# Stage borders of a long kernel: next stage's loads, tables and first tiles moved into the stage before

## The chip, the cores and the metric

The kernel runs on one core of a Trainium2 chip. Five engine programs, PE (matmuls), DVE (vector), ACT (activations), POOL (elementwise) and SP (DMA issue), run side by side and order themselves by semaphores. The metric is the device time of one execution in microseconds.

## The reference, cut to what matters

```python
xn = _layernorm(x)                                       # x: 16 batches, 512 x 128
s = _L0_attn_ref(xn, ...)                                # two causal 32-tap convolutions, gated by each other
x = x + s * _silu(_L0_ffn_ref(xn, ...))                  # two layers, below
xn = _layernorm(x)
s = _L1_attn_ref(xn, ...)                                # 16 heads of 8, full softmax over 512 positions
x = x + s * _silu(_L1_ffn_ref(xn, ...))                  # soft mixture of experts
...
def _layer(x, wqkv, qs, ksc, wo, lg, lb, w1, b1, w2, b2):
    q, k, v = jnp.split(shift_token(x) @ wqkv, 3, axis=-1)
    q, k = rotary_xpos(l2norm(q) * qs, l2norm(k) * ksc)
    x = x + local_attention(q, k, v) @ wo                # windows of 64 and the window before
    h = shift_token(x)
    h = (h - mu) / jnp.sqrt(var + 1e-05) * lg + lb
    a, g = jnp.split(h @ w1 + b1, 2, axis=-1)
    return x + (a * jax.nn.gelu(g, approximate=False)) @ w2 + b2
```

## The kernel before, in words

Each stage is a class with one function for each engine, which writes that engine's instructions in their final order; there is no scheduler. The stages are Norm (0 to 90 us), Conv (to about 150), Mix (to 199), Local and Ffn of layer 0 (to 789 and 954), Local and Ffn of layer 1 (to about 1534 and 1698), Experts (to 2198) and Full (to the end).

Between two stages every engine waits in `stage.over(lane)` for the last result of the stage. Then SP issues the next stage's weight loads, and the first instructions wait for those.

**Norm.** One batch at a time, 16 batches. DVE takes the statistics (L141, L145), for four batches at once the reciprocal root (L88 to L96), normalises (L157) and adds a bias to the projected tile (L171). PE transposes and projects, ACT copies the transposed tile three times (L209, L216, L217).

**Local.** 64 tiles `u` of 128 positions. Loop `i` runs from -11 to 66, and each engine does in step `i` the stages of several tiles: PE projects queries and keys of tile `i` + 11 into PSUM banks 0 and 1 (L492), ACT squares them (L583, L592), DVE multiplies them with rotary tables (L622, L630: "swing" and "cross"), POOL adds the halves (L471), and for each four tiles computes 1/norm in 14 small operations (L442 to L453) and multiplies with it (L464). In a later step POOL divides the probabilities (L435). The first 11 steps only fill this pipeline (the warm-up); until DVE has read both banks of a tile, PE can't project the next one. `tables` (L609, L612) multiplies the rotary tables with the scales once in a layer. Mix ends with 16 stores of its result that ACT issues (L346).

**Ffn.** 16 batches. PE transposes the residual (`norm`, L104 from R), DVE computes statistics, root and normalised tile, PE transposes back (`back`, L104 from f_hn), ACT scales and shifts it (`put`, L779), PE multiplies with the gate half (L755), with the down weights of the batch before (L761) and with the other half (L767); `norm` and `back` use one PSUM bank. One matmul of 512 columns shows as two instructions.

**Experts** takes 16 steps of about 28 us. **Full** first makes bf16 parts of queries and keys (`heads`, L1453, then POOL L1346 to L1356 and ACT L1577, L1582), writes them to DRAM and reads them back as 72 rows of a [96, 3, 16, 512] tile, whose 32 upper rows DVE zeroes first (`blank`, L1653, L1654); three further rows hold ones and the maxima. Then 64 maxima of batch 0 (L1471, L1676), and the main loop, which begins with the first L1486.

## Time and profile before

| | us |
|---|---|
| median of 3 runs (lowest, highest) | 3175.76 (3173.25, 3178.57) |
| profiled execution, its own time | 3177.57 |
| its span | 3175.8 |
| PE busy | 2821.0 (89%) |
| DVE busy | 2359.4 (74%) |
| ACT busy | 1791.7 (56%) |
| POOL busy | 1356.3 (43%) |

Busy time is an average over stages with different limits: 89% of PE says little of a single border. The mean granted TensorE clock was 0.953 of full speed.

### The profile page before, as it was taken

Reading aid. Unit: us, or ns where it says so; the run is one execution under the profiler, and the core shown is the slowest. Engines: PE = TensorE matmul, PEld = TensorE weight load, DVE = VectorE, ACT = ScalarE, POOL = GpSimd, SP = SyncE. Lnnn points to the kernel's source line nnn. Section 1 sums busy time; section 2 is a strip of 40 time slices with the busy share of each in tenths; the row PEclk is TensorE's granted clock in tenths of the full one; section 3 lists DMA queues with packets and bytes.
Section 4 is the critical chain, followed back from the end, with each engine's and each line's share of the span. In section 5 each row is a group of like instructions: output and inputs, shape, how many; then the busy total and the mean of one; then the engine's idle time right before and its main releaser. Section 6 shows DMA issues by size and latency. Waiting matters only on the chain.

```text
span 3175.8 us, 55691 instructions
## 1 busy us (share of the span) xinstructions
PE 2821.0 (89%) x20844; PEld 1525.1 (48%) x20844; DVE 2359.4 (74%) x5007; ACT 1791.7 (56%) x4719; POOL 1356.3 (43%) x1356
## 2 busy tenths in 40 slices
PE   4867999997895999998794899997599999999998
PEld 3734666664442666665442566664133333333332
DVE  8537898974876898985685666653788888888882
ACT  3325777764322776776222666652077677676776
POOL 0018989882006998895000111110234443434332
PEclk8878999999997999999997999998599999999999
DMA  6520111111000111111001111100443343424330
GB/s 148 142 74 15 34 30 31 34 27 31 1 0 21 36 25 36 28 33 37 7 1 53 37 37 31 41 17 24 122 110 102 102 113 88 120 80 119 96 83 15
DMA packets 165820, 173.55 MB, mean 55 GB/s; under 512 B 22123, under 2 KB 153365, under 8 KB 161045
## 3 DMA queue, kind: packets, MB, share of 16 engines
q1 hardware_dynamic: 156958, 162.66, 19.4%
q10 hardware_dynamic: 8592, 7.31, 0.7%
q8 instruction: 166, 2.72, 0.4%
q14 instruction: 104, 0.85, 0.1%
HBM read 85.27 MB, written 55.31 MB: 44 GB/s over the span
## 4 chain that ended last, share of the span: by engine, by line
PE 76%; DVE 10%; ACT 7%; issue 3%; DMA 2%; POOL 1%; SPq 1%; POOLq 0%; ACTq 0%; DVEq 0%
PE ps L1496 8%; PE ps L492 7%; PE ps L1486 7%; PE ps L104 7%; PE ps L1471 7%; PE ps L526 4%; PE ps L512 4%; PE ps L544 4%; PE ps L504 3%; PE ps L483 3%; PE ps L755 3%; PE ps L761 3%; PE ps L767 3%; ACT l_pm L566 2%; PE ps L926 2%
## 5 line engine op out<-in xcount | busy, mean ns | idle before, releaser
L1676 DVE TENSOR_REDUCE h_mx<-ps 128x1 f32<-128x512 f32 x1024 | 647.8, 683 | 87.6 <-PE ps L1471 87.2
L1601 ACT ACTIVATE h_pt<-ps 128x512 f32<-128x512 f32 x1024 | 548.9, 601 | 210.3 <-PE ps L1486 208.8
L566 ACT ACTIVATE l_pm<-ps,l_nmx 128x128 f32<-128x128 f32 x1024 | 360.5, 378 | 206.2 <-DVE l_nmx L639 206.2
L1471 PE MATMUL ps<-h_ks,h_qs 96*128 96x512 bf16 x1024 | 396.6, 389 | 29.5 <-DMA h_ks<-in_ones 23.9
L1486 PE MATMUL ps<-h_qs,h_ks 96*128 96x512 bf16 x1024 | 386.8, 383 | 2.9 <-ACT h_pt L1601 2.6
L471 POOL TENSOR_TENSOR l_t<-l_t 128x1024 f32<-128x1024 f32 x128 | 302.4, 2362 | 62.6 <-DVE l_t L630 62.6
L492 PE MATMUL ps<-l_wq,R 128*128 128x512 f32 x512 | 266.1, 646 | 68.4 <-DVE l_t L630 45.3
L435 POOL TENSOR_TENSOR l_pm<-l_pm,l_rc 128x1024 f32<-128x1024 f32 x128 | 243.1, 1899 | 133.8 <-DVE l_rc L655 132.4
L1496 PE MATMUL ps<-h_pt,h_va 128*32 128x512 f32 x2048 | 272.5, 604 | 0.0
L464 POOL TENSOR_TENSOR l_t<-l_t,l_inv 128x1024 f32<-128x1024 f32 x128 | 243.7, 1904 | 0.0
L1486 PEld LDWEIGHTS ps<-h_qs,h_ks 96*128 96x128 bf16 x1024 | 98.5, 97 | 283.1 <-ACT h_pt L1601 182.1
L622 DVE TENSOR_TENSOR l_t<-ps,l_tc 128x512 f32<-128x512 f32 x256 | 171.3, 669 | 84.8 <-PE ps L492 84.0
L566 ACT ACTIVATION_READ_ACCUMULATOR l_pm<-ps,l_nmx 128x1 f32 x1024 | 222.3, 217 | 0.0
L492 PEld LDWEIGHTS ps<-l_wq,R 128*128 128x128 f32 x512 | 102.0, 204 | 213.6 <-issue 148.9
L639 DVE TENSOR_REDUCE l_nmx<-ps 128x4 f32<-128x512 f32 x256 | 164.0, 682 | 39.9 <-PE ps L526 37.3
L903 POOL TENSOR_TENSOR e_eb<-e_eb,e_rb 128x2048 f32<-128x2048 f32 x16 | 57.6, 3602 | 297.2 <-DVE e_rb L1184 297.2
L1471 PEld LDWEIGHTS ps<-h_ks,h_qs 96*128 96x128 bf16 x1024 | 100.7, 98 | 160.3 <-DVE h_mx L1676 66.5
L630 DVE TENSOR_TENSOR l_t<-ps,l_ts 128x512 f32<-128x512 f32 x256 | 174.3, 681 | 0.7
L504 PEld LDWEIGHTS ps<-ident_s,l_pm 128*128 128x128 f32 x1024 | 118.6, 141 | 104.1 <-issue 69.9
L504 PE MATMUL ps<-ident_s,l_pm 128*128 128x128 f32 x1024 | 138.1, 275 | 33.6 <-ACT l_vt L578 24.8
L428 POOL MEMSET l_kt<- 128x512 f32 x2 | 1.1, 528 | 373.2 <-DVE m_s L352 194.8
L678 DVE TENSOR_REDUCE l_ss<-l_sq 128x16 f32<-128x1024 f32 x128 | 154.5, 1207 | 0.0
(215 smaller groups left out, 5890.4 us busy)
## 6 DMA issues: line engine op xcount, KB each, us to landing
qk_scratch<-h_part SPq DMA_DIRECT2D x96, 384.0 KB, 3.5
h_qs<-qk_scratch SPq DMA_DIRECT2D x16, 1152.0 KB
h_ks<-qk_scratch SPq DMA_DIRECT2D x16, 1152.0 KB
c_w<-in_taps SPq DMA_DIRECT2D x16, 1024.0 KB, 7.6
l_vs<-l_vt SPq DMA_DIRECT2D x32, 512.0 KB, 5.7
l_vs<-l_vt SPq DMA_DIRECT2D x32, 384.0 KB, 3.7
a_xin<-in_x SPq DMA_DIRECT2D x16, 256.0 KB, 5.5
s_scratch<-m_s ACTq DMA_DIRECT2D x16, 256.0 KB, 5.8
```

The source lines that it names most:

```text
L104: ins_ = pe.e.transpose(out[:, 128 * c:128 * c + 128], ins(c), ident)
L435: g.e.tensor_tensor(self.PM[:, k], self.PM[:, k], bc(self.rc[:, k, :], (2, 128)), ALU.mult).then_inc(s["scaled"], 1)
L464: g.e.tensor_tensor(t, t, bc(self.inv[:, b % 2, 16 * c:16 * c + 16], (2, 64)), ALU.mult).then_inc(s["unit"], 1)
L471: g.e.tensor_tensor(t, t, self.T2[:, u % 2, :], ALU.add).then_inc(s["mixed"], 1)
L492: ins = pe.e.matmul(ps[:, h, :], R[:, b, c * 128:c * 128 + 128], WQ[:, h * 512:h * 512 + 512], start=True, stop=True)
L504: ins = pe.e.transpose(ps[:, 6 + half, 128 * w_:128 * w_ + 128], self.PM[:, k, 4 * half + w_, :], self.ident)
L566: ins = a.e.activation(self.PM[:, k, w8, :], ps[:, 4 + half, 128 * (w8 % 4):128 * (w8 % 4) + 128], ACT.Exp, bias=self.nmx[:, k, w8:w8 + 1] ...
L1471: pe.e.matmul(ps[:, at % 3, :], QS[0:KR, k, h, 128 * qt:128 * qt + 128], KS[0:KR, k, h, :], start=True, stop=True).then_inc(self.seen, 1)
L1486: pe.e.matmul(ps[:, 3 + at % 3, :], KS[0:KR, k, h, 128 * kt:128 * kt + 128], QS[0:KR, k, h, :], start=True, stop=True).then_inc(self.weigh ...
L1496: ins = pe.e.matmul(ps[32 * j:32 * j + 32, 7, :], self.VA[:, k, at:at + 32], self.PT[:, key % 2, j, n, :], start=(kt == 0), stop=(kt == 3) ...
L1601: a.e.activation(self.PT[:, key % 2, j, n, :], ps[:, 3 + at % 3, :], ACT.Exp, scale=1.0 / math.sqrt(8.0)).then_inc(self.exp, 1)
L1676: v.e.tensor_reduce(mx[:, b % 2, u:u + 1], ps[:, at % 3, :], AX, ALU.max, negate=True).then_inc(self.maxed, 1)
```

## The change

In Norm the normalising moves from DVE to ACT, with a `shift` of minus mean times root for each four batches (in the program after, L202 is the new activation, L162 the old L171).

```diff
-        def norm(b):
-            q, j = b // 4, b % 4
-            v.settle()
-            v.wait_ge(self.turned, b - 1)
-            for c in range(NT):
-                ins = v.e.tensor_scalar(xn[:, b % 2, c, :], xin[:, b % 8, c, :], mv[:, q % 2, j, c, 0:1],
-                                        self.rs[:, q % 2, 4 * j + c:4 * j + c + 1], ALU.subtract, ALU.mult)
-            ins.then_inc(self.normed, 1)
...
+        def norm(b):
+            q, j = b // 4, b % 4
+            a.wait_ge(self.scales, q + 1)
+            a.wait_ge(self.turned, b - 1)
+            for c in range(NT):
+                at = 4 * j + c
+                ins = a.e.activation(self.xn[:, b % 2, c, :], self.xin[:, b % 8, c, :], ACT.Identity,
+                                     bias=self.shift[:, q % 2, at:at + 1], scale=self.rs[:, q % 2, at:at + 1])
```
The tiles of both Local and both Ffn stages now lie in one `Shared` object, so that SP fetches the weights of layer 0's Local when Conv is over, Local 1's during Ffn 0, each Ffn's during its Local. Local 0's `tables` runs in step 5 of Mix, Local 1's in step 8 of Ffn 0. No common wait stands between these stages; the first two projections wait for what they read. In the warm-up odd tiles use PSUM banks 4 and 5.

```diff
+        bank, old = self.banks(u), u if u >= self.AHEAD else u - 1
+        self.weights(pe)
+        self.given(pe, b)
+        if u == 0 and self.layer:
+            pe.wait_ge(self.fs["normed"], NB * self.layer)
+        if u == 1 and self.layer:
+            pe.wait_ge(self.fs["hid"], 3 * NB * self.layer)
+        if u == 1 and self.layer == 0:
+            self.mix.over(pe)
+        if u >= 2 or self.layer:
+            pe.wait_ge(s["sq"], 2 * (o + old))
+            pe.wait_ge(s["swung"], 2 * (o + old))
+            pe.wait_ge(s["crossed"], 2 * (o + old))
+        for h in range(2):
+            ins = pe.e.matmul(self.k.ps[:, bank + h, :], self.R[:, b, c * 128:c * 128 + 128],
+                              self.WQ[:, h * 512:h * 512 + 512], start=True, stop=True)
+        ins.then_inc(s["qk"], 1)
+
...
+            def next_layer():
+                local[1].project(pe, 0)
+                local[1].project(pe, 1)
+            local[0].tensor(pe, ffn[0].early_tensor(pe))
...
+            local[0].fetch(sp)
...
+            ffn[0].fetch(sp)
+            local[0].sync(sp)
+            local[0].over(sp)
+            local[1].fetch(sp)
+            ffn[0].over(sp)
+            ffn[1].fetch(sp)
+            local[1].sync(sp)
```
In Ffn the transposed residual has two banks (0, 1), the back-transposed tile bank 2, the down product bank 3, the gate products banks 4 and 5, the others 6 and 7. Statistics run two batches ahead, the root goes to POOL (`g_root`), and the norms of the first two batches are made inside the last steps of Local (`early_tensor` and its like, at steps 54 to 62).

```diff
+    def early_tensor(self, pe):
+
+        def guest(i):
+            if i == 54:
+                pe.wait_ge(self.ls["sq"], 128 * (self.layer + 1))
+                pe.wait_ge(self.ls["swung"], 128 * (self.layer + 1))
+                pe.wait_ge(self.ls["crossed"], 128 * (self.layer + 1))
+                self.pe_norm(pe, 0)
+                self.pe_norm(pe, 1)
+            if i == 61:
+                pe.wait_ge(self.ls["kput"], 64 * (self.layer + 1))
+                self.pe_back(pe, 0)
...
                 for n, m in enumerate(self.M):
-                    pe.wait_ge(s["gate"], 3 * (o + b - 1) + n + 1)
-                    pe.e.matmul(ps[0:m, 2 + n, :], self.W1[:, 341 + 128 * n:341 + 128 * n + m], self.HT[:, b % 2, :],
+                    at = 3 * b + n
+                    pe.wait_ge(s["gate"], 3 * o + at - 1)
+                    pe.e.matmul(ps[0:m, 4 + at % 2, :], self.W1[:, 341 + 128 * n:341 + 128 * n + m], self.HT[:, b % 2, :],
                                 start=True, stop=True).then_inc(s["upg"], 1)
+            if b + 2 < NB:
+                norm(b + 2)
+            if b == NB:
...
+                    if n == 1 and b + 1 < NB:
+                        back(b + 1)
...
+    def g_root(self, g, b):
+        s, o, k = self.s, NB * self.layer, b % 2
+        x, y, t = self.vt[:, :], self.rs[:, k, :], self.tmp[:, :]
+        g.wait_ge(s["stats"], o + b + 1)
+        g.wait_ge(s["normed"], o + b - 1)
+        g.settle()
+        g.step(g.e.tensor_scalar(x, self.mv[:, k, :, 1], 1e-5, None, ALU.add))
+        g.settle()
+        g.step(g.e.tensor_scalar(y.bitcast(I32), x.bitcast(I32), -0.5, 1597463007.0, ALU.mult, ALU.add))
...
+            guest(b)
+            if b + 2 < NB:
+                stats(b + 2)
             if b + 1 < NB:
                 norm(b + 1)
```
In Full the tiles of queries and keys have 75 rows instead of 96 and lie apart by slot, so that nothing is zeroed. Its weights are loaded in step 2 of Experts, the heads and values of batch 0 are made inside step 14, and the first 10 of its 64 maxima inside step 15. `heads(1, 0, 0)` and `heads(1, 0, 1)` stand at maxima 12 and 16 instead of 6 and 10.

```diff
+    H, D, KR = 16, 8, 75
+    FIRST = 10
...
+    def early_sync(self, sp):
+
+        def guest(b):
+            if b == 2:
+                dsts = (self.WA[:, :, :], self.WV[:, :], self.cb[:, :], self.BV[:, :], self.RC[:, :, :],
+                        self.RT[:, :, :, :])
+                for dst, src in zip(dsts, self.ins):
+                    sp.e.dma_start(dst, src).then_inc(self.w, 16)
+                self.sp_constants(sp, 0)
+            if b == 14:
+                self.sp_parts(sp, 0, 0)
+            if b == 15:
+                self.sp_parts(sp, 0, 1)
...
+        for u in range(self.FIRST, 64):
+            if u == 12:
...
+    def early_vector(self, v):
+        def guest(b, place):
+            if b == 14 and place < 4:
+                v.wait_ge(self.w, 32 + 96)
+                self.v_heads(v, 0, place // 2, place % 2, 0)
+            if (b, place) == (14, 4):
+                self.v_values(v, 0, 0)
+            if b == 15 and place >= 3:
+                for u in range(4) if place == 3 else range(4, self.FIRST):
+                    self.v_maximum(v, 0, u)
+        return guest
```
ACT at the start of Norm, before (a_xs is the transposed tile, R the residual, which gets its shifted copy):

```order
L209 ACT_TABLE_LOAD
L209 COPY a_xs<-ps 128x512 x2
L216 COPY R<-a_xs 64x512
L217 COPY R<-a_xs 64x512
L209 COPY a_xs<-ps 128x512
L216 COPY R<-a_xs 64x512
```

The same place after:

```order
L202 ACT_TABLE_LOAD
L202 ACTIVATE a_xn<-a_xin,a_shift,a_rs 128x128 x8
L210 COPY a_xs<-ps 128x512
L202 ACTIVATE a_xn<-a_xin,a_shift,a_rs 128x128 x4
L210 COPY a_xs<-ps 128x512
L221 COPY R<-a_xs 64x512
L222 COPY R<-a_xs 64x512
L202 ACTIVATE a_xn<-a_xin,a_shift,a_rs 128x128 x4
```

Four activations per batch, which write the normalised tile a_xn, now stand ahead of each copy of a later tile.

PE in the steady state of Ffn, one batch and the start of the next, before (f_ht is the normalised tile, f_hh the gated one, f_hn the tile before it is turned back, R the residual):

```order
L104 MATMUL ps<-ident_s,f_hn 128x128 x4
L104 MATMUL ps<-ident_s,R 128x128 x4
L755 MATMUL ps<-f_ht,f_w_0 128x512 x2
L755 MATMUL ps<-f_ht,f_w_0 85x512
L761 MATMUL ps<-f_hh,f_w_0 128x512 x3
L767 MATMUL ps<-f_ht,f_w_0 128x512 x2
L767 MATMUL ps<-f_ht,f_w_0 85x512
```

The same place after:

```order
L843 MATMUL ps<-f_ht,f_w 128x512 x2
L843 MATMUL ps<-f_ht,f_w 85x512
L104 MATMUL ps<-ident_s,R 128x128 x4
L854 MATMUL ps<-f_hh,f_w 128x512 x3
L863 MATMUL ps<-f_ht,f_w 128x512
L104 MATMUL ps<-ident_s,f_hn 128x128 x4
L863 MATMUL ps<-f_ht,f_w 128x512
L863 MATMUL ps<-f_ht,f_w 85x512
```

The products with the gate half now come first, `norm` stands behind them, and `back` inside the third group instead of at its end.

PE at the end of Experts and the start of Full, before (L1010 is the second expert product, L1453 `heads`, L1460 `values`, L1471 the maxima's products):

```order
L104 MATMUL ps<-ident_s,e_ea 128x128 x4
L953 MATMUL ps<-e_slt,e_w 128x512
L104 MATMUL ps<-ident_s,e_ea 128x128 x8
L953 MATMUL ps<-e_slt,e_w 128x512 x2
L1010 MATMUL ps<-e_w,e_ht 128x128 x16
L1021 MATMUL ps<-e_pr,e_eat 128x128 x16
L1453 MATMUL ps<-R,h_wa 128x512 x4
L1460 MATMUL ps<-h_wv,R 128x128 x4
L1471 MATMUL ps<-h_ks,h_qs 128x512 x6
L1453 MATMUL ps<-R,h_wa 128x512
L1471 MATMUL ps<-h_ks,h_qs 128x512 x4
```

The same place after (L1177 is the second expert product, L1669 the maxima's product):

```order
L104 MATMUL ps<-ident_s,e_ea 128x128 x4
L1114 MATMUL ps<-e_slt,e_w 128x512
L104 MATMUL ps<-ident_s,e_ea 128x128 x8
L1114 MATMUL ps<-e_slt,e_w 128x512 x2
L1669 MATMUL ps<-h_ks,h_qs 128x512 x4
L1177 MATMUL ps<-e_w,e_ht 128x128 x16
L1669 MATMUL ps<-h_ks,h_qs 128x512 x6
L1189 MATMUL ps<-e_pr,e_eat 128x128 x16
L1669 MATMUL ps<-h_ks,h_qs 128x512 x2
L1654 MATMUL ps<-R,h_wa 128x512
```

Four maxima now stand ahead of the second expert product and six behind it, and `heads` and `values` of batch 0 no longer stand here.

## Rows read from the trace of the kernel before

**Rows 1.** Busy time by stretch, PE, PEld, DVE, ACT, POOL, PEclk, DMA
```profile
0.00:90.00 90.00, 49.85 (x208) 38.12 (x210) 72.84 (x273) 30.32 (x49) 3.72 (x5) 0.91 0.54 131
...
216.00:286.00 70.00, 45.45 (x138) 19.94 (x139) 48.02 (x68) 21.62 (x46) 48.57 (x47) 0.73 0.00 1
...
800.00:952.00 152.00, 138.96 (x403) 63.55 (x401) 123.23 (x430) 44.58 (x63) 0.00 (x0) 1.00 0.00 1
```

**Rows 2.** Costliest groups, DVE, 0 to 90 us (Norm)
```profile
L171 DVE TENSOR_TENSOR Z<-ps,bin_s 128x512 f32<-128x512 f32 x32 | 30.4, 1031 | 5.9 <-PE ps L195 5.9
L157 DVE TENSOR_SCALAR a_xn<-a_xin,a_mv,a_rs 128x128 f32<-128x128 f32 x64 | 17.7, 340 | 0.7 <-PE ps L104 0.3
```

**Rows 3.** Costliest groups of ACT, whole span
```profile
L1080 ACT ACTIVATE g_jk<-g_xn 128x128 f32<-128x128 f32 x64 | 18.8, 296 | 16.8 <-DVE g_xn L1176 16.8
...
L216 ACT COPY R<-a_xs 64x512 f32<-64x512 f32 x16 | 9.9, 620 | 0.4
```

**Rows 4.** Timeline, Mix to first attention layer
```profile
199.06 13.35 ACTq L346 DMA_DIRECT2D s_scratch<-m_s  x16
...
212.03 3.75 PE L492 MATMUL ps<-l_wq,R 128*128 128x512 f32 x4 [14.11 <-DMA l_qs<-in_k_scale]
...
218.52 2.35 POOL L471 TENSOR_TENSOR l_t<-l_t 128x1024 f32<-128x1024 f32 x1 [18.01 <-DVE l_t L630]
```

**Rows 5.** Costliest groups of POOL, 300 to 780 us
```profile
L453 POOL TENSOR_TENSOR l_inv<-l_inv,l_nt 128x64 f32<-128x64 f32 x39 | 12.6, 322 | 3.2
```

**Rows 6.** Timeline, first L435 of layer 0, first DVE read of layer 1
```profile
287.93 1.90 POOL L435 TENSOR_TENSOR l_pm<-l_pm,l_rc 128x1024 f32<-128x1024 f32 x1 [1.12 <-DVE l_rc L655]
...
964.76 0.69 DVE L622 TENSOR_TENSOR l_t<-ps,l_tc 128x512 f32<-128x512 f32 x1 [2.11 <-PE ps L492]
```

**Rows 7.** Costliest groups, PE, 800 to 952 us, shapes apart
```profile
L755 PE MATMUL ps<-f_ht,f_w 128*128 128x512 f32 x63 | 30.4, 605 | 0.9 <-ACT f_ht L779 0.9
...
L761 PE MATMUL ps<-f_hh,f_w 85*128 85x512 f32 x32 | 16.4, 592 | 0.0
...
L104 PE MATMUL ps<-ident_s,R 128*128 128x128 f32 x56 | 9.2, 287 | 12.2 <-ACT f_ht L779 12.2
```

**Rows 8.** Timeline, first feed-forward stage, its start and its end
```profile
789.11 0.66 PE L104 MATMUL ps<-ident_s,R 128*128 128x128 f32 x4 [1.49 <-DVE R L661]
...
806.38 2.74 PE L755 MATMUL ps<-f_ht,f_w 128*128 128x512 f32 x6
...
941.59 2.84 PE L755 MATMUL ps<-f_ht,f_w 128*128 128x512 f32 x6 [0.87 <-ACT f_ht L779]
...
952.35 1.51 DVE L821 SCALAR_TENSOR_TENSOR R<-ps,f_b,R 64x512 f32<-64x512 f32 x2 [1.69 <-PE ps L761]
```

**Rows 9.** Timeline, Experts to Full
```profile
2176.09 1.13 DVE L1217 TENSOR_SCALAR e_go<-ps,e_ra 128x128 f32<-128x128 f32 x4 [2.80 <-PE ps L1021]
...
2185.66 1.88 PE L953 MATMUL ps<-e_slt,e_w 128*128 128x512 f32 x4
...
2196.72 1.13 DVE L1217 TENSOR_SCALAR e_go<-ps,e_ra 128x128 f32<-128x128 f32 x4 [3.85 <-PE ps L1021]
...
2208.81 3.47 DVE L1653 MEMSET h_ks<- 32x4096 uint32 x1 [10.96 <-DMA h_rt<-in_rope_t]
...
2255.30 3.17 PE L1471 MATMUL ps<-h_ks,h_qs 96*128 96x512 bf16 x6 [23.89 <-DMA h_ks<-in_ones]
...
2282.05 16.81 DVE L1676 TENSOR_REDUCE h_mx<-ps 128x1 f32<-128x512 f32 x28
...
2284.68 1.60 SPq L1301 DMA_DIRECT2D qk_scratch<-h_part  x3
...
2289.67 0.31 SPq L1306 DMA_DIRECT2D h_ks<-qk_scratch  x1
...
2297.53 0.63 PE L1486 MATMUL ps<-h_qs,h_ks 96*128 96x512 bf16 x1
...
2298.60 0.61 PE L1471 MATMUL ps<-h_ks,h_qs 96*128 96x512 bf16 x1 [0.43 <-DMA h_ks<-qk_scratch]
```

More of the change, by code:

```diff
@@ new lines, in early_gpsimd, with guest, gpsimd, v_stats @@
+    def early_gpsimd(self, g):
+        def guest(i):
+            if i in (56, 57):
+                self.g_root(g, i - 56)
+        return guest
+    def gpsimd(self, g):
+        for b in range(2, NB):
+            self.g_root(g, b)
+    def v_stats(self, v, b):
+        s, o, k = self.s, NB * self.layer, b % 2
+        v.wait_ge(s["turned"], o + b + 1)
+        v.wait_ge(s["stats"], o + b - 1)
+        for c in range(NT):
+            v.step(v.e.bn_stats(self.st[:, k, c, :], self.k.ps[:, k, 128 * c:128 * c + 128]))
+        v.settle()
+        v.wait_ge(s["root"], o + b - 1)
+        for c in range(NT):
+            ins = v.e.bn_aggr(self.mv[:, k, c, :], self.st[:, k, c, :])
+        ins.then_inc(s["stats"], 1)
@@ L1800, in program @@
                               mix.kept)
-        full = Full(k, ctx, XT2, X1D, GD, QKD, MXD, I[:, :], wqk, ones, none, wvT, woT, bqk, row(bv, 128),
-                    row(bo, 128), rope_c.rearrange("s p t -> p s t"),
-                    rope_t.rearrange("(c p) s d -> p c s d", p=128), out)
+        full.room(ctx, experts)
         def tensor_program(e):
@@ L1825, in vector_program, with tables @@
             conv.over(v)
-            mix.vector(v)
-            mix.over(v)
-            for stage in layers:
-                stage.vector(v)
-                stage.over(v)
+            def tables(layer, place):
+                return lambda at: local[layer].tables(v) if at == place else None
+            mix.vector(v, tables(0, 5))
+            local[0].vector(v, ffn[0].early_vector(v))
+            ffn[0].vector(v, tables(1, 8))
+            local[1].vector(v, ffn[1].early_vector(v))
+            ffn[1].vector(v, lambda at: None)
+            ffn[1].over(v)
             for g in (GX, GS):
                 v.step(v.e.tensor_scalar(g[:, :], g[:, :], math.sqrt(128.0), None, ALU.mult))
-            experts.vector(v)
-            experts.over(v)
+            experts.vector(v, full.early_vector(v))
             full.vector(v)
@@ L1849, in scalar_program @@
             mix.scalar(a)
-            mix.over(a)
-            for stage in layers:
-                stage.scalar(a)
-                stage.over(a)
-            experts.scalar(a)
-            experts.over(a)
+            for i in range(2):
+                local[i].scalar(a, ffn[i].early_scalar(a))
+                ffn[i].scalar(a)
+            ffn[1].over(a)
+            experts.scalar(a, full.early_scalar(a))
             full.scalar(a)
@@ L1861, in gpsimd_program @@
             mix.over(g)
-            for stage in layers:
-                if stage in layers[0::2]:
-                    stage.gpsimd(g)
-                stage.over(g)
-            experts.gpsimd(g)
-            experts.over(g)
+            for i in range(2):
+                local[i].gpsimd(g, ffn[i].early_gpsimd(g))
+                ffn[i].gpsimd(g)
+            ffn[1].over(g)
+            experts.gpsimd(g, full.early_gpsimd(g))
             full.gpsimd(g)
```

742 lines of the change are left out of this document (430 added, 312 removed).

## The prediction

> **What bounds the kernel now.** I read the busy time by stretch first, then the costliest groups of the stretches that the change touches, then the timeline across each border. PE is busy for 89% of the span, so only the places where it is not are open to a change that takes no product away. In Norm, 0 to 90 us, DVE works 72.84 us, 4.6 per batch, and PE 49.85. In the first warm-up, 216 to 286 us, PE works 45.45 of 70, DVE 48.02, POOL 48.57 and ACT 21.62: no engine is full, they wait for one another in a ring. In the feed-forward, 800 to 952, PE works 138.96 of 152 and POOL nothing [rows 1]. So the change is worth what it takes from the borders, from the rings of the two warm-ups, and from the 13 us that PE idles in each feed-forward. I price it by stages, and each stage from the end of the one before.
>
> **Norm.** DVE loses the 64 normalising instructions, 17.7 us over 16 batches, 1.11 us per batch; the bias additions, 1.90 us per batch, stay [rows 2]. DVE idles 5.9 us behind PE in all, so it sets the pace, and 15 batches behind the first would be 16.6 us shorter if nothing took its place. Something does, once in four batches: ACT can't normalise the next group before DVE has made its root, and the copy that PE needs stands behind that on ACT. Four activations, a copy of 0.6 and a projection of about 2 us then follow the root, against 3.1 us of work that DVE has meanwhile (an addition and a batch's statistics); with semaphores about 2 us late, in three groups 6, and 1.5 at the end, where the last batch goes through more engines: **-9**. ACT has three copies of 0.62 per batch and four activations of 128 columns, for which L1080 with 0.30 is nearest [rows 3]: 3.1 us per batch, just below DVE's remaining 3.4. The bounds: nothing is gained where ACT needs what DVE needed before, 4.6 us [rows 1], which is 0.68 us for each activation, more than a copy of four times the columns; so I keep -4 to -12.
>
> The Trainium skill speaks against the -9, "ScalarE: Activation LUTs", section "What ACT_TABLE_LOAD costs": an activation with an immediate scale and bias takes 186 ns + 0.833 ns per column and each pointer operand adds 93 ns, and back-to-back ones overlap by 93 ns. With both pointers an estimate from that page is 0.39 to 0.48 us each, about 3.4 to 3.75 us of ACT per batch, and the term would be -5 to -9, within the forecast's own range. L1080 with its 0.30 has other operands, so no row of before settles it.
>
> **Mix to the first attention layer.** Before, all wait for Mix's end at 199.06, SP then issues its loads, and PE starts at 212.03 behind a load, after 14.11 us idle [rows 4]. The loads now land during Mix. But not all 14 us are free: ACT issues 16 stores for 13.35 us from 199.06 on [rows 4], stands in them until 212.4, and must square the first tile before DVE's sums of that tile and before the third projection (the second set of banks carries one tile further). The gain at the start is the step from 218.52, the first L471, to about 214.4: **-4**. If the stores did not hold ACT it would be -14.
>
> The ring: PE projects, DVE reads four times, PE projects again; eleven tiles take the 69.4 us from the first L471 at 218.52 to the first L435 at 287.93 [rows 4, 6]. With two sets of banks PE runs one tile ahead, and the ring opens to the busiest engine, POOL: 48.57 us of work in the 70 us [rows 1]. POOL continuous would be 48.6 + about 1, so at most 20 us are to be had. POOL has only L471 (2.35 us) in the first four steps, and DVE, 48.02 us for some 13 tiles, brings one every 3.7 us, so it waits some 7 us, at the start and for the first root. I take 13.8, less 0.8 since PE's clock stays low in part of it: **-13**, bounds -6 (half the ring) and -20. Together Local 0: **-17** (-10 to -24).
>
> **The second attention layer.** Here ACT issues no stores. Before, the last addition of the feed-forward ends at 953.86 [rows 8] and DVE's first read is at 964.76 [rows 6]. Now two projections stand ahead of the last down product and the tables are ready, so the read follows the addition: -10.9. The ring is the same, without low clock at its start: -13.1. **-24** (-15 to -28). In the middle of both layers nothing changes; their last steps get five small insertions on each engine, and POOL's two roots there delay a division by about 1.1 us. I take +1 for each layer, in the feed-forward terms below.
>
> **Feed-forward.** A step was 9.66 us: (941.59 - 806.38) / 14 [rows 8]. PE's work in it is 18 instructions 0.43 us apart (six are 2.74 long, the last of them 0.6 [rows 7, 8]), 7.74 us, and 0.9 us of transposes. Of the idle time, 12.2 us of the stretch stand before L104 and wait for ACT's `put` [rows 7]: with one bank for `norm` and `back`, PE must wait for `put` before the next batch. With two banks and the statistics two batches ahead that wait has other work behind it. New is the limit that the gate products alternate two banks instead of three: the third waits for the first one's gelu, which begins when that product ends, 0.43 + 0.60 us in, and lasts about as long as a copy of 512 columns, 0.62 [rows 3]; with two semaphores about 1.9 us against the 1.72 of two products: +0.2. So 8.9 us per step; 8.65 if nothing waits, 9.66 if the wait only moves. 14 steps: -11 (0 to -14).
> At the start, PE's first transpose at 789.11 had waited for the last addition and the second gate product starts at 806.38 [rows 8]. Now the first gate product can follow Local's last one, which ended 1.49 us before, at 787.6; its step has no down product yet but its chain is still cold, so I put the second 10.4 us later, at 798: -8.4. At the end, 941.59 to 953.86 was 12.3 us; the down product of the last batch now waits for an addition that DVE does behind the gating, 14.6: +2.3. With the +1 from above **-16**; in Ffn 0 the tables stand inside step 8, three DVE operations of about 0.69 [rows 6], half of them hidden by DVE's slack: **-15**. Bounds -3 and -22 each.
>
> POOL's root is 14 small operations in sequence. Row L453, 0.32 us with about 0.1 between two [rows 5], is for 64 columns where these have 4; 14 of them are 5.2 us at most. That is under a step of 8.9, and the result is wanted a step later.
>
> **Experts to Full.** Before: the last expert output is scaled at 2196.72 and the main loop's first L1486 is at 2297.53, 100.8 us; between them loads, six zeroings of 3.47 us, heads, parts to DRAM and back (first maximum at 2255.30), and 64 maxima at 0.60 us [rows 9]. What is left: 54 maxima, 32.4 us, and the second batch's heads among them. The old 64 took 42.2 us, of which 38.4 are the maxima, so 3.8 for the rest, and 37 with the start. The fold of the first half and the parts of the second batch keep their distance from the end (28 maxima are 16.81 us, and L1471 of batch 1 began 1.07 us behind the first L1486 [rows 9]), so neither is freed nor late.
>
> The work moved into Experts' last two steps is not hidden. In step 14: four heads at 0.86 us of PE, values 1.0, one wait for DVE: +5.5. In step 15 the first four maxima stand behind the last up products, which ended at 2187.54. The parts of keys are written and read back only when SP has stored step 14's output, scaled by 2177.2; a write issued at 2284.68 was read back from 2289.67 and used at 2298.60, 13.9 us [rows 9]. There are 10.3. So PE waits about 4 us with the second expert product behind it. With ten maxima (2.0 of PE's time that nothing covers, 1.3 of waits): +7.3. Together +12.8, and 100.8 - 37 - 12.8 = **-51**. Bounds: -62 if the read-back is in time, -35 if PE waits twice in each step.
>
> **Sum.** -9 - 17 - 24 - 15 - 16 - 51 = -132 against the profiled execution's 3177.57: 3045.6, and 3044 against the median, which lies 1.8 lower. I predict 3044.
>
> **Rivals.**
> 1. *The feed-forward's wait only moves* (to DVE's order, statistics first, or to POOL's root). For it: DVE works 123 of 152 us there [rows 1], and its statistics now wait for PE behind the gate products. Against it: DVE loses 12 small root operations. Both stages keep 9.66 us per step, +22: 3066; with half their start gains gone too, 3075.
> 2. *Full's gain is eaten in Experts.* If SP's or PE's queue waits for the parts in both steps, each a whole DRAM trip of 13.9 us, +28 - 4: 3068.
> 3. *The rings don't open*, because DVE or a low clock holds them: half of 26, 3057.
> 4. *Slower.* The 75-row products. The maxima's and the weights' products, 2048 of them, bound the main loop; should a product with 75 rows take 66 ns more than one with 96, that is 135 us and cancels everything, and any more makes it slower. Against it: L761 with 85 rows takes 592 ns, and L755 with 128 rows 605 [rows 7]; the number of rows doesn't show.
> 5. *No effect*, since the stages' ends are bound by loads anyway: ruled out by PE's idle 14 and 24 us behind loads that have nothing to wait for [rows 4, 9].
>
> **How the numbers follow.** My forecast, 3025 to 3055: 0.60. Rival 1: 0.14. Rival 2: 0.12. Rival 3: 0.08. Rival 4: 0.03. The rest, 0.03, lies below 3025. With about 0.2%, 6 us, as what a measurement can tell from no change, faster is 0.96, same 0.01, slower 0.03. For 8 in 10 the range takes in the first three rivals and the bounds that may add up on the good side: 3015 to 3080.
>
> **What would show it.** Right: the second layer's first DVE read within 1 us of the last feed-forward addition; the first L435 about 18 us earlier than before, measured from Mix's end, in layer 0 and about 24 from the feed-forward's end in layer 1; 8.9 us from gate product to gate product; Experts' last two steps 13 us longer and the main loop 37 us behind them. Wrong: 9.6 us per feed-forward step with PE idle behind DVE or POOL; PE idle over 10 us in step 15 behind the key tile; products of the main loop above 0.39 us.

## The result, and the profile after

The kernel takes 3047.73 us after the change (four executions, 3041.84 to 3051.62), against 3174.51 for the kernel before (four executions, 3170.20 to 3178.57): a ratio of 0.96, interval 0.9581 to 0.9618. The prediction was 3044, with 3015 to 3080 as its range. The profiled execution took 3048.87, its span 3047.1.

I cut both spans at the borders that the prediction names. The stages' lengths, in us, each from the end of the one before:

| stage (to which row) | before | after | difference | predicted |
|---|---|---|---|---|
| Norm, Conv, Mix (last write of Mix's result by DVE) | 199.03 | 193.89 | -5.1 | -9 |
| layer 0, start (first warm-up addition on POOL) | 19.49 | 13.63 | -5.9 | -4 |
| layer 0, ring (first division on POOL) | 69.41 | 58.03 | -11.4 | -13 |
| layer 0, rest of attention | 499.69 | 499.66 | 0.0 | 0 |
| layer 0, feed-forward (last addition) | 166.24 | 146.08 | -20.2 | -15 |
| layer 1, start | 13.53 | 2.69 | -10.8 | -10.9 |
| layer 1, ring | 68.75 | 58.06 | -10.7 | -13.1 |
| layer 1, rest of attention | 495.63 | 499.67 | +4.0 | 0 |
| layer 1, feed-forward | 166.30 | 145.19 | -21.1 | -16 |
| Experts to step 13's output | 452.17 | 452.29 | +0.1 | 0 |
| Experts, step 14 | 25.85 | 31.48 | +5.6 | +5.5 |
| Experts, step 15 | 20.63 | 29.80 | +9.2 | +7.3 |
| to the main loop's first product | 100.81 | 36.30 | -64.5 | -63.8 |
| main loop to the end | 878.27 | 880.33 | +2.1 | 0 |

The sum is -128.7; the prediction's terms make -132. Busy time by stretch of the kernel after, with the columns of [rows 1], for the three stretches that answer to them:

```profile
0.00:85.00 85.00, 49.48 (x204) 38.54 (x206) 56.48 (x213) 53.44 (x113) 3.72 (x5) 0.88 0.58 138
205.00:265.00 60.00, 38.20 (x135) 18.29 (x135) 47.37 (x68) 22.58 (x50) 49.38 (x47) 0.83 0.05 20
773.00:895.00 122.00, 122.00 (x361) 55.01 (x360) 85.32 (x232) 39.69 (x56) 37.04 (x185) 1.00 0.01 3
```

In the feed-forward PE shows no idle time in this stretch: 122.00 of 122 us. In the warm-up POOL is still the busiest, 49.38 of 60. In Norm no engine is full, and the groups of that stretch (line, engine, operation, tiles, shapes and count; then busy us and mean ns; then idle time ahead of them) tell who waits:

```profile
L162 DVE TENSOR_TENSOR Z<-ps,bin_s 128x512 f32<-128x512 f32 x32 | 30.3, 1027 | 18.2 <-PE ps L186 18.2
L202 ACT ACTIVATE a_xn<-a_xin,a_shift,a_rs 128x128 f32<-128x128 f32 x64 | 26.2, 482 | 21.6 <-DVE a_shift L153 21.4
...
L104 PE MATMUL ps<-ident_s,a_xn 128*128 128x128 f32 x64 | 13.1, 341 | 35.5 <-ACT a_xn L202 35.4
```

DVE's addition waits 18.2 us for PE where it waited 5.9 [rows 2]; PE waits 35.5 for ACT's normalised tiles, and ACT 21.4 for the shift, the last operation behind DVE's root.

The timeline from Mix to the first layer, and from the first feed-forward to the second layer (PEld is PE's weight load):

```profile
193.93 11.48 ACTq L351 DMA_DIRECT2D s_scratch<-m_s  x16
...
205.45 0.60 ACT L648 ACTIVATE l_sq<-ps 128x512 f32<-128x512 f32 x1 [15.07 <-issue]
...
207.52 2.35 POOL L516 TENSOR_TENSOR l_t<-l_t 128x1024 f32<-128x1024 f32 x1 [12.15 <-DVE l_t L702]
...
211.03 2.36 POOL L516 TENSOR_TENSOR l_t<-l_t 128x1024 f32<-128x1024 f32 x1 [1.16 <-DVE l_t L702]
...
773.30 2.89 PE L843 MATMUL ps<-f_ht,f_w 128*128 128x512 f32 x6
...
775.10 0.23 PEld L843 LDWEIGHTS ps<-f_ht,f_w 128*85 128x85 f32 x2 [0.75 <-ACT f_gg L890]
...
782.06 2.89 PE L843 MATMUL ps<-f_ht,f_w 128*128 128x512 f32 x6
...
895.47 2.89 PE L843 MATMUL ps<-f_ht,f_w 128*128 128x512 f32 x6
...
909.78 1.51 DVE L986 SCALAR_TENSOR_TENSOR R<-ps,f_b,R 64x512 f32<-64x512 f32 x2 [3.84 <-PE ps L854]
911.33 0.69 DVE L694 TENSOR_TENSOR l_t<-ps,l_tc 128x512 f32<-128x512 f32 x1
```

ACT stands in the 16 stores until 205.4, and everything behind its first square waits. From there a tile comes every 3.51 us. A feed-forward step takes (895.47 - 773.30) / 14 = 8.73 us, against 9.66 [rows 8]. In it the weights of the third gate product wait for ACT's gelu of the first (f_gg), and the six instructions take 2.89 us where they took 2.74 [rows 8]. The second layer's first read follows the last addition with no gap.

The timeline at the end of Experts:

```profile
2100.67 1.13 DVE L1396 TENSOR_SCALAR e_go<-ps,e_ra 128x128 f32<-128x128 f32 x4 [2.46 <-PE ps L1189]
2101.82 0.38 SPq L1054 DMA_DIRECT2D g_scratch<-e_go  x1
2102.25 1.83 SPq L1486 DMA_DIRECT2D qk_scratch<-h_part  x3
2107.37 0.32 SPq L1490 DMA_DIRECT2D h_ks<-qk_scratch  x1
2110.24 1.88 PE L1114 MATMUL ps<-e_slt,e_w 128*128 128x512 f32 x4
2116.09 1.98 PE L1669 MATMUL ps<-h_ks,h_qs 75*128 75x512 bf16 x4 [3.98 <-issue]
2117.87 6.02 PE L1177 MATMUL ps<-e_w,e_ht 128*128 128x128 f32 x32
...
2166.77 0.63 PE L1725 MATMUL ps<-h_qs,h_ks 75*128 75x512 bf16 x1
```

SP writes the parts of the keys (L1486) only when it has stored step 14's output; they come back too late for the first maxima, and PE stands still for 3.98 us. The products behind then run slowly: 6.02 us for the 32 instructions that took 3.84 before. The window behind the wait, with the columns of [rows 1], shows a granted clock of 0.61; under it the same products in the kernel before:

```profile
2118.00:2124.00 6.00, 6.00 (x35) 5.87 (x34) 1.28 (x4) 0.00 (x0) 0.00 (x0) 0.61 0.00 0
```

```profile
2188.23 3.84 PE L1010 MATMUL ps<-e_w,e_ht 128*128 128x128 f32 x32 [0.69 <-ACT e_ht L1059]
```

The main loop's products keep their time, 391 ns with 75 rows beside 389 with 96, by the groups of the two pages, before and after:

```profile
L1471 PE MATMUL ps<-h_ks,h_qs 96*128 96x512 bf16 x1024 | 396.6, 389 | 29.5 <-DMA h_ks<-in_ones 23.9
```

```profile
L1669 PE MATMUL ps<-h_ks,h_qs 75*128 75x512 bf16 x1024 | 397.9, 391 | 9.2 <-DVE h_mx L1918 4.7
```

### The profile page after: what moved, and what is told of

The parts are those of the page before. It is cut to its first block, busy times and chain, and to the rows that moved or that the text cites. A ratio compares the mean times of both kernels' runs of the same rounds, so it can differ in the third digit from the quotient of the medians.

```text
span 3047.1 us, 55764 instructions
## 1 busy us (share of the span) xinstructions
PE 2800.5 (92%) x20844; PEld 1520.0 (50%) x20844; DVE 2257.6 (74%) x4557; ACT 1815.1 (60%) x4783; POOL 1444.8 (47%) x1802
## 4 chain that ended last, share of the span: by engine, by line
PE 77%; DVE 9%; ACT 7%; issue 3%; POOL 2%; DMA 1%; ACTq 0%; POOLq 0%; SPq 0%; DVEq 0%
PE ps L1735 8%; PE ps L1725 7%; PE ps L104 7%; PE ps L1669 7%; PE ps L541 6%; PE ps L590 4%; PE ps L576 4%; PE ps L608 4%; PE ps L568 3%; PE ps L554 3%; PE ps L843 3%; PE ps L854 3%; PE ps L863 3%; PE ps L1087 2%; ACT l_pm L631 2%
## 5 line engine op out<-in xcount | busy, mean ns | idle before, releaser
L1669 PE MATMUL ps<-h_ks,h_qs 75*128 75x512 bf16 x1024 | 397.9, 391 | 9.2 <-DVE h_mx L1918 4.7
L1725 PE MATMUL ps<-h_qs,h_ks 75*128 75x512 bf16 x1024 | 388.0, 384 | 2.8 <-ACT h_pt L1852 2.5
L541 PE MATMUL ps<-l_wq,R 128*128 128x512 f32 x512 | 249.0, 611 | 29.2 <-DVE l_t L702 29.1
L1725 PEld LDWEIGHTS ps<-h_qs,h_ks 75*128 75x128 bf16 x1024 | 98.8, 98 | 284.2 <-ACT h_pt L1852 182.5
L1669 PEld LDWEIGHTS ps<-h_ks,h_qs 75*128 75x128 bf16 x1024 | 101.0, 99 | 139.6 <-DVE h_mx L1918 64.8
L104 PE MATMUL ps<-ident_s,l_t 128*128 128x128 f32 x1024 | 143.7, 284 | 25.2 <-POOL l_t L509 23.9
```

Source lines behind the costliest of these rows:

```text
L104: ins_ = pe.e.transpose(out[:, 128 * c:128 * c + 128], ins(c), ident)
L541: ins = pe.e.matmul(self.k.ps[:, bank + h, :], self.R[:, b, c * 128:c * 128 + 128], self.WQ[:, h * 512:h * 512 + 512], start=True, stop=True)
L1669: pe.e.matmul(self.k.ps[:, at % 3, :], self.QS[k][:, h, 128 * qt:128 * qt + 128], self.KS[k][:, h, :], start=True, stop=True).then_inc(sel ...
L1725: pe.e.matmul(ps[:, 3 + at % 3, :], KS[k][:, h, 128 * kt:128 * kt + 128], QS[k][:, h, :], start=True, stop=True).then_inc(self.weighed, 1)
```

## The experiments

Each kernel is the changed one with one more edit. Theory A is the prediction's account of the stage, corrected by the profile above; B is the rival named with it. For each I give the median of the timed executions with its interval against the kernel before, and the stage from the profiled one. Between executions of one kernel up to 11 us come and go, and the medians of the kernel before, taken beside the different experiments, lie between 3172.2 and 3178.7 us, so a stage's own rows decide where an edit is worth less. What a profile gains or loses beyond the stage lies mostly at the ends of the two attention layers, whose rest takes about 495.5 or 499.6 us whatever the edit (the clock, below).

**Norm, who normalises (x1).** DVE normalises again, as before.

```diff
+        def norm(b):                       # in DVE's program
+            v.wait_ge(self.turned, b - 1)
+                ins = v.e.tensor_scalar(self.xn[:, b % 2, c, :], xin[:, b % 8, c, :], mv[...], self.rs[...], ALU.subtract, ALU.mult)
-        def norm(b):                       # in ACT's program
-                ins = a.e.activation(self.xn[:, b % 2, c, :], self.xin[:, b % 8, c, :], ACT.Identity, ...)
```

> The changed kernel with one part undone: Norm's normalising is on DVE again, everything else as changed. Theory A (the move itself gives what Norm gained, and its price on ACT is why that was 5.1 us and not 9): Mix's last addition ends at 199.0 us instead of 193.9 and all that follows shifts by 5.1, 3053 us in all. Theory B (Norm ended earlier for another reason, or the move costs something later, since ACT carries more): less than 2 us of difference, 3048 to 3050.

Measured: Norm to Mix 199.87 us, 6.0 longer than after. The median, 3044.96 (ratio 0.9563 to 0.9609), is not above that of the change, and does not show these 6 us: its executions were 3055.79 once and 3044.84 to 3045.00 three times. The stage says that moving the work to ACT gives 6 us; the medians leave it open, since the clock differs. The profiled execution, the longest, had the low clock at the end of both layers. Compared at the same mean granted clock, the totals go the way of the stage: at 0.971 these three took 3044.84 to 3045.00 and the change 3041.84; at 0.966 to 0.967 it is 3055.79 against 3048.87 and 3051.62, so 3 to 7 us.

**Norm, when the root is made (x2).** Statistics and root run eight batches ahead instead of six, and the wait for ACT's old shift stands ahead of the root alone.

```diff
-            v.wait_ge(self.normed, 4 * q - 4)
             for c in range(NT):
...
+                v.wait_ge(self.normed, 4 * q - 4)
                 v.step(v.e.tensor_scalar(self.vt[:, :], ...
-        for b in range(6):
+        for b in range(8):
             stat(b)
-            if b + 6 < NB:
-                stat(b + 6)
+            if b + 8 < NB:
+                stat(b + 8)
```

> The changed kernel, but DVE takes the statistics of Norm eight batches ahead instead of six, so that the root of the second group of four is made before the first bias addition, and later roots a whole group earlier. Theory A (ACT's 21.4 us of idle time behind the shift are the missing gain): Norm ends 4 to 8 us earlier, Mix's last addition at 186 to 190 us, 3040 to 3044 in all. Theory B (ACT's own work, 3.4 us per batch, and PE's chain behind it bound Norm): at most 1.5 us earlier, 3046 to 3048.

Measured: 3030.24 (0.9509 to 0.9557); Norm to Mix 181.85, 12.0 shorter than after and more than A had. The same groups in this kernel:

```profile
L202 ACT ACTIVATE a_xn<-a_xin,a_shift,a_rs 128x128 f32<-128x128 f32 x64 | 26.2, 482 | 6.8 <-DVE a_shift L153 6.5
...
L104 PE MATMUL ps<-ident_s,a_xn 128*128 128x128 f32 x64 | 11.3, 306 | 17.5 <-ACT a_xn L202 17.4
```

ACT's wait for the shift falls from 21.4 to 6.5 us and PE's wait for ACT from 35.4 to 17.4. The activations cost the same 482 ns in both. So the moment at which the root is made took 12 us of the move's gain; the two edits, the statistics further ahead and the later wait, were not tried apart.

**The rings (x3).** One set of banks, one projection ahead; the weights still come early.

```diff
-        return 4 if u % 2 and u < self.AHEAD else 0
+        return 0
-        bank, old = self.banks(u), u if u >= self.AHEAD else u - 1
+        bank, old = self.banks(u), u
...
-                local[1].project(pe, 1)
```

> The changed kernel with one set of PSUM banks in both warm-ups, so that each projection waits until DVE has read the tile before; the early start and the early loads stay. Theory A (the ring was opened by the second set): from the first addition on POOL to its first division 69 and 71 us as before instead of 58.0 and 60.7, 22 us more in all, 3070. Theory B (the early start with a higher clock shortened the warm-up): less than 6 us more, up to 3054.

Measured: 3058.12 (0.9599 to 0.9641). The rings take 65.06 and 69.39 us, 7.0 and 11.3 longer than after. The first tiles of layer 1, where nothing else disturbs them, by POOL's additions in this kernel:

```profile
914.60 2.35 POOL L516 TENSOR_TENSOR l_t<-l_t 128x1024 f32<-128x1024 f32 x1 [26.02 <-DVE l_t L702]
921.00 2.34 POOL L516 TENSOR_TENSOR l_t<-l_t 128x1024 f32<-128x1024 f32 x1 [4.05 <-DVE l_t L702]
927.42 2.34 POOL L516 TENSOR_TENSOR l_t<-l_t 128x1024 f32<-128x1024 f32 x1 [4.08 <-DVE l_t L702]
```

A tile takes 6.4 us with one set and 3.5 with two. The second set of banks is most of the rings' gain, 18.4 of 22.1 us.

**The feed-forward's root (x4, x10).** First, DVE makes the root again, directly behind the statistics; POOL does nothing here.

```diff
-        for b in range(2, NB):
-            self.g_root(g, b)
...
         ins.then_inc(s["stats"], 1)          # in v_stats
+        v.step(v.e.tensor_scalar(self.vt[:, :], self.mv[:, k, :, 1], 1e-5, None, ALU.add))
+        rsqrt_steps(v, self.rs[:, k, :], self.vt[:, :], self.tmp[:, :], 0, 10)
+        v.e.scalar_tensor_tensor(self.rs[:, k, :], ...).then_inc(s["root"], 1)
```

> The changed kernel, but the root in both feed-forward stages is on DVE again, right behind the statistics; the order, the banks and the two batches ahead stay. Theory A (the order and the banks gave the shorter step, the move of the root only frees DVE): DVE's 85 of 122 us become 119, the step goes from 8.73 us to 8.7 to 9.2, 0 to 13 us more in all, 3048 to 3061. Theory B (the step was held by DVE, and the move to POOL is what shortened it): the step is back at 9.66, 26 us more, 3074.

Measured: 3101.35 (0.9732 to 0.9773); the two feed-forwards take 174.67 and 175.22 us, 28.6 and 30.0 more than after, and more than either theory said. Timeline of PE:

```profile
813.09 0.66 PE L104 MATMUL ps<-ident_s,f_hn 128*128 128x128 f32 x4 [1.63 <-DVE f_hn L950]
...
815.30 2.89 PE L843 MATMUL ps<-f_ht,f_w 128*128 128x512 f32 x6
...
825.91 2.89 PE L843 MATMUL ps<-f_ht,f_w 128*128 128x512 f32 x6
```

A step takes 10.6 us, since the next batch's normalising stands behind the root on DVE. That mixes two things, the work and its place, so the next kernel puts the same root at the end of DVE's step, behind the addition:

```diff
             self.v_stats(v, ...)
...
                 ins.then_inc(s["radd"], 1)
+            if b + 2 < NB:
+                self.v_root(v, b + 2)
```

> The root of both feed-forward stages on DVE, as in the run that made a step 10.6 us long, but at the end of DVE's step, behind the addition, and not between the statistics and the next normalised tile. Theory A (there the normalised tile, and PE's transpose of it, waited for the root that stood ahead of it on DVE, 1.63 us of PE's idle time in each step; DVE's load is not the limit): the step is 8.7 to 9.2 us, 146 to 153 us for each stage, 3048 to 3062 in all. Theory B (DVE is simply full with the root): the step stays above 9.8 us, over 160 us for each stage, 3075 or more.

Measured: 3067.53 (0.9648 to 0.9677); the feed-forwards take 159.02 and 157.19. PE, and DVE in the same step:

```profile
805.88 2.89 PE L843 MATMUL ps<-f_ht,f_w 128*128 128x512 f32 x6
...
813.27 0.66 PE L104 MATMUL ps<-ident_s,f_hn 128*128 128x128 f32 x4 [0.62 <-DVE f_hn L953]
...
815.48 2.89 PE L843 MATMUL ps<-f_ht,f_w 128*128 128x512 f32 x6
```

```profile
805.22 1.60 DVE L988 SCALAR_TENSOR_TENSOR f_hh<-ps,f_b,f_gg 128x512 f32<-128x512 f32 x2 [0.95 <-PE ps L863]
806.75 1.50 DVE L993 SCALAR_TENSOR_TENSOR R<-ps,f_b,R 64x512 f32<-64x512 f32 x2
808.28 0.17 DVE L941 TENSOR_SCALAR f_vt<-f_mv 128x4 f32<-128x4 f32 x1
...
810.47 0.16 DVE L944 SCALAR_TENSOR_TENSOR f_rs<-f_tmp,f_rs 128x4 f32<-128x4 f32 x1
810.66 0.89 DVE L932 BATCH_NORM_STATS2 f_st<-ps 128x6 f32<-128x128 f32 x4
```

The step is 9.60 us, between the two theories: of x4's 1.9 us above the change's 8.73, 1.0 was the place and 0.9 is the work. DVE's step has one long gap left, 0.95 us behind a product, and PE still waits 0.62 us for DVE's normalised tile; that the step is now a loop through a nearly full DVE is read from these rows and was not tried further. With the root on DVE, the order and the second bank give the step next to nothing against before's 9.66. The stages are still 7.2 and 9.1 us shorter than before, most of it outside the steady steps. The root on POOL with the old order and one bank was not run, so what the move alone would give stays open.

**Experts' step 15 (x5).** SP writes and reads back the key parts in step 14, ahead of step 14's output.

```diff
             if b == 14:
                 self.sp_parts(sp, 0, 0)
-            if b == 15:
                 self.sp_parts(sp, 0, 1)
```

> The changed kernel, but SP writes and reads back the parts of the keys before it stores the output of Experts' step 14, not after. Theory A (PE's wait of 3.98 us in step 15 comes from that order on SP's queue): keys land about 6 us earlier, the wait is gone and the second expert product runs at full clock (6.02 us becomes 3.84), step 15 is 4 to 6 us shorter, 3042 to 3044 in all. Theory B (the keys are late because of POOL's and ACT's parts or the read itself): step 15 shortens by less than 1.5 us.

Measured: 3036.52 (0.9547 to 0.9576); step 15 takes 24.62 us, 5.2 less. Timeline of SP and of PE:

```profile
2088.11 1.69 SPq L1486 DMA_DIRECT2D qk_scratch<-h_part  x3
2095.39 0.31 SPq L1490 DMA_DIRECT2D h_ks<-qk_scratch  x1
2095.75 0.36 SPq L1054 DMA_DIRECT2D g_scratch<-e_go  x1
```

```profile
2102.66 1.88 PE L1114 MATMUL ps<-e_slt,e_w 128*128 128x512 f32 x4
2104.38 0.81 PE L1668 MATMUL ps<-h_ks,h_qs 75*128 75x512 bf16 x3
...
2105.77 3.74 PE L1177 MATMUL ps<-e_w,e_ht 128*128 128x128 f32 x32
```

The first maxima follow the up products at once, and the expert products are back at 3.74 us.

**The ten early maxima (x6).** All 64 stand behind Experts (`FIRST = 10` becomes 0).

> The changed kernel without maxima in Experts' step 15; all 64 stand at Full's start, heads and values stay inside step 14. Theory A (the ten maxima cost more in step 15 than they save): step 15 takes 20.6 us instead of 29.8, the start of Full 42.5 instead of 36.3, 3 us less in all, 3045. Theory B (they are half hidden there, and the step stays long for another reason): step 15 stays at 26 us or more and the whole is 3 to 6 us longer.

Measured: 3043.76 (0.9567 to 0.9596). Step 15 takes 20.71 us and the way to the main loop 43.00: together 63.7, against 66.1 after, and 64.1 to 64.2 in five kernels with the early maxima (x2, x3, x4, x7, x9) where the products behind PE's wait were less slow (in x7 the 32 took 4.82 us). As placed, the early maxima give nothing: what they take from the end, step 15 pays. With the wait gone they do give something: in x5 the same two stretches take 60.9 us, 2.8 less than without early maxima.

**The 16 stores (x7).** SP issues Mix's stores instead of ACT.

```diff
-        for b in range(NB):                 # at the end of Mix's ACT program
-            a.e.dma_start(self.S1D[b], self.S1[:, b, :]).then_inc(self.stored, 16)
...
             mix.over(sp)
+            mix.store(sp)
             ffn[0].fetch(sp)
```

> The changed kernel, but SP issues Mix's 16 stores instead of ACT. Theory A (ACT, held in 11.5 us of issuing, keeps the first attention layer from starting): the first addition on POOL follows Mix's end by 2.7 us as in the second layer, not by 13.6; 10.9 us less, 3037 in all. Theory B (something else holds the start: the stores' traffic, or the ring): less than 3 us.

Measured: 3032.76 (0.9536 to 0.9568); the start of layer 0 is 3.33 us instead of 13.63. Timeline:

```profile
193.96 9.96 SPq L352 DMA_DIRECT2D s_scratch<-m_s  x16
...
194.56 0.60 ACT L649 ACTIVATE l_sq<-ps 128x512 f32<-128x512 f32 x1 [4.14 <-PE ps L542]
...
197.26 2.36 POOL L517 TENSOR_TENSOR l_t<-l_t 128x1024 f32<-128x1024 f32 x1 [1.85 <-DVE l_t L703]
```

The whole 10.3 us was ACT standing in its issues.

**Full's first work (x8).** Heads, parts and values of the first batch, and all 64 maxima, go behind Experts again; the 75 rows and the early weights stay.

```diff
-            if b == 14:
-                self.g_heads(g, 0, place)
...
+        for s in range(2):                  # PE and DVE, behind Experts
+            heads(0, s, 0)
+            heads(0, s, 1)
+        values(0)
         for u in range(self.FIRST, 64):
```

> The changed kernel with nothing of Full inside Experts but the early loads: heads, values and parts of batch 0 and all maxima follow Experts. Theory A (the overlap with Experts is worth about a fifth of the border's gain, the rest is from the early loads and the missing zeroings): from the last expert output to the main loop about 69 us (27 for heads, parts and their trip through DRAM, 42 for the maxima) instead of 36.3, Experts' last two steps 46.5 instead of 61.3, 18 us more in all, 3066. Theory B (what is moved into Experts is not hidden at all): less than 6 us more.

Measured: 3075.16 (0.9662 to 0.9691). Steps 14 and 15 are back at 25.84 and 20.77 us, and the way to the main loop is 77.89: the three make 124.5, against 97.6 after. So the overlap gives 26.9 us, over half of the border's 49.7 and more than A's figure, and the rest, from 147.3 to 124.5, comes from loads, zeroing and the other parts of the edit, which were not taken apart.

**The clock at the layers' ends (x9).** Eight products of the bf16 mask into an unused bank in the last steps of each layer, whose results nothing reads.

```diff
+            if 63 <= i <= 65:
+                for _ in range(3 if i < 65 else 2):
+                    pe.e.matmul(self.k.ps[:, 3, :], self.pulse[0], self.pulse[1], start=True, stop=True)
```

> The changed kernel plus eight bf16 products of the mask tile into an unused PSUM bank at the end of each attention layer (steps 63 to 65), whose results nothing reads. Both attention layers took 499.7 us from POOL's first division to the last output product in the changed kernel's profile, and the second layer 495.6 before and 495.5 in six of the runs so far; the granted clock fell to half in those last steps. Theory A (the clock, which falls where PE idles near the end, is all of that difference): with PE kept busy both layers take 495.0 to 496.0 us, up to 8 us less in all, 3039 to 3044. Theory B (the feed-forward's first norms, set into the last steps, cost the 4 us): both layers stay at 499 or more, or get longer by the products' own 3 us.

Measured: 3038.91 (0.9558 to 0.9586), all four between 3036.56 and 3039.1; the rest of attention is 495.58 in both layers, as A has it. Without the products the last steps of layer 1 in the kernel after, PE by timeline, then windows as above:

```profile
1465.38 6.33 PE L576 MATMUL ps<-l_ot,l_wo 128*128 128x512 f32 x8 [0.78 <-DVE l_ot L744]
```

```profile
1450.00:1456.00 6.00, 3.86 (x75) 3.00 (x76) 3.39 (x7) 4.89 (x24) 1.90 (x1) 1.00 0.01 3
...
1460.00:1466.00 6.00, 4.28 (x41) 3.63 (x42) 1.41 (x3) 1.87 (x2) 0.00 (x0) 0.54 0.01 1
```

and with them:

```profile
1457.92 0.38 PE L828 MATMUL ps<-masks_s,identb_s 128*128 128x512 bf16 x1 [0.16 <-issue]
1458.54 3.70 PE L576 MATMUL ps<-l_ot,l_wo 128*128 128x512 f32 x8 [0.24 <-DVE l_ot L744]
```

**Together (x11, x12).** The earlier root, the earlier parts and the stores on SP in one kernel:

> The changed kernel with three edits together that each shortened it alone: Norm's statistics eight batches ahead (12.0 us), Mix's stores issued by SP (10.3 us), and the parts of the keys ahead of the output store (3.9 to 5.2 us). Theory A (they lie in stages of their own and add up): 26 to 28 us less, 3020 to 3022 in all. Theory B (SP, which now carries the stores and the trip of the keys, or the earlier start collides with other transfers): less than 20 us, above 3028.

Measured: 3016.21 (0.9484 to 0.9519): 31.5 below the change. Their stages alone had given 12.0, 5.2 and 10.3, 27.5 in all. Norm to Mix was 178.92, 3 us shorter than in x2 with the same code there (x12 below: 181.57), the start of layer 0 3.33, step 15 23.00. Both layers' rests were 499.5 and 499.7, the low clock. With the eight products as well:

> The version with three edits (statistics eight batches ahead, Mix's stores on SP, the keys' parts ahead of the output store) plus the eight products whose results nothing reads at the end of each attention layer. Theory A (they hold PE's clock there in every execution, and the edits add up): both attention layers take 495.6 us from the first division to the last output product, where the version with three edits took 499.5 and 499.7, and the whole is 8 us shorter than its 3016 us, 3006 to 3011, with less spread. Theory B (the clock at that place is chance, and the products don't hold it): at least one of the two layers at 499 or more, 3011 to 3018.

Measured: 3012.99 (0.9482 to 0.9508), five executions between 3012.44 and 3014.02, above A's 3006 to 3011; both rests 495.49, as A has it. This is the best version, 34.7 us below the change and 160 below the kernel before. The median is only 3.2 us below the three edits', less than their scatter of 6.8, so the products' gain in the total is not settled; that all five executions lie within 1.6 us fits them.

## Why the prediction was right, point by point

The time is within 4 us of the number given, and the likeliest case is the one that came: the borders, rings and feed-forwards gave nearly the sum. Some of it is luck: Norm fell 4 us short, layer 1 6.5 (4.0 of them its last steps), and the feed-forwards gave 10.3 too much, which cancelled; and the executions of the change alone lie 9.8 us apart.

**Norm**, -9, measured -5.1. The 16.6 us that DVE's loss of work would give can be had: with the root in time (x2) the stage is 17.2 shorter than before, though ACT, busy for 44.7 of the 49 us from 22 to 71, is then the fullest engine and not DVE (42.8). What was mis-sized is "about 2 us late, in three groups 6, and 1.5 at the end": the lateness takes 11.5 of 16.6. The activation is 482 ns, not L1080's 296. The Trainium skill, "ScalarE: Activation LUTs", section "What ACT_TABLE_LOAD costs", gives, as an estimate, 0.39 to 0.48 us with both pointers, and the trace agrees with the upper figure; the -5 estimated from it hits the term too, but not by its cause, since x2 gains 12 us more with the same activations.

**Layer 0's start and ring**, -17, measured -17.2. The stores were seen as the bound of the start, and x7 shows it: without them it is -16.2 where I put -14. The ring opened to what the busiest engines allow: 3.51 us for each of the first four tiles, in which POOL waits for DVE, and then POOL's work with few gaps; x3 puts 18.4 of the two rings' 22.1 us on the second bank; the other 3.7 weren't taken apart. In the sum POOL's idle time in the ring was put at 7 us and is about 8.7 (58.03 less the 49.38 that it works).

**Layer 1**, -24, measured -21.5, plus 4.0 in its last steps. The start was met to 0.1. The ring's 13.1 was 2.4 too much: 1.7 by the same idle time of POOL, and 0.7 because this ring took 68.75 before and not 69.4; both rings now take 58 us. The +4.0 is no effect of the change that can be shown: PE's busy share in the last steps is like before's, yet the granted clock falls to 0.54 there, and the eight instructions of the output products take 6.33 us instead of 3.70. Layer 0 had that in both profiles. In the seven kernels that leave layer 1 alone and have no added products (x1, x2, x5 to x8, x11), its rest is 495.5 in five and 499.7 in two.

**Feed-forward**, -15 and -16, measured -20.2 and -21.1. The step was put at 8.9 and is 8.73, which is 13.0 for 14 steps and not 11. The third gate product does wait for ACT's gelu, as the argument had it, but that costs 0.15 us and not 0.2, and for the rest PE works without a gap, at nearly the 8.65 given for a step in which nothing waits. In Ffn 0 the start gave 10.7 and not 8.4 (773.30 is 8.1 us behind Local's end, not 10.4), the tail cost 3.5 instead of 2.3, and Local's +1 wasn't there. The step of the argument that was incomplete is the root: I put it on POOL "under a step" and gave the shorter step to the bank and the order. (By [rows 5] its 14 operations come to about 5.7 us and not 5.2; they take 3.9.) x10 shows that with the root on DVE the step stays at 9.6, so POOL's share is the condition for the step's 13 us; 7.2 and 9.1 us of the stages' gain stay without it. Rival 1 named that danger, DVE's order, and it is what x4 and x10 bring about.

**Experts to Full**, -51, measured -49.7. Step 14 was met to 0.1. In step 15 the wait, 3.98 us, was the predicted 4, and x5 removes it; the miss of 1.9 lies behind it, in products that took 6.02 us instead of 3.84. The way to the main loop was met to 0.7. The ten early maxima take about 6 us from the end by the prediction's own price, and 7.3 stand against them in step 15; it did not weigh the two, and as placed they give nothing (x6). The main loop is 2.1 longer: 1.28 of it is ACT's table load, which now stands behind the first product instead of ahead of it; the other 0.8 is within what comes and goes there (879.2 to 881.0 us in the ten further kernels whose main loop has the same code).

**Rivals.** 1 and 2 did not happen, for the reasons above; of 2's two long waits there was one short one. 3 did not: the rings gave 22.1 of 26. 4 is dead: 75 rows take 391 ns and 96 took 389. 5 was ruled out by the waits and is.

## What to carry to other kernels

Price a border by what the next stage's first engine still holds in its queue, not by the loads alone: here 16 DMA issues on ACT and one store ahead of the keys' trip on SP cost 10 and 5 us after everything else had been moved. When work goes to another engine, look for the result that it needs from the engine it left, and make that result early: here the stage gained 5 us from the same normalising on ACT with the root late, and 17 with it early. And where a ring of engines is opened by a bank, check that the fullest engine can keep the new pace: the second bank and the new order are worth next to nothing to the feed-forward's step if DVE must make the root (9.60 against 9.66 us).

## What the runs showed of the hardware

The granted clock at the end of a layer differs between executions, with the same instructions in that stage: where it falls towards 1.2 GHz (0.54 in 6 us) the attention's rest is 499.6 us, where it stays at 2.4 GHz 495.5, with PE working 3.4 to 3.9 of 6 us ahead of that in either case. Eight short products in these steps went with the high level in all four layers that were profiled with them; without them 12 of 24 profiled layers had it (4 of 12 first layers, 8 of 12 second ones), so four of four by chance is unlikely, but not excluded. The clock was also low behind the 3.98 us in which PE waited for the key tile, 0.61 in the 6 us from 2118.

Issuing 16 DMAs took ACT's queue 13.35 us before [rows 4] and 11.48 after, during which ACT started nothing; SP took 9.96 for the same. Small operations on POOL are not much slower than on DVE: 128x4 takes 0.20 us, one every 0.28, against 0.16 and 0.20 on DVE.
